# Softplus's minimum on ScalarE, and the first norm's inverse deviation in PSUM

**Trace summary.** One profiled execution on the slowest core, in us unless ns is written; L12 is line 12 of the kernel. 1 busy time (PEld: TensorE's weight loads), 2 busy tenths in 40 slices (PEclk: granted clock), 3 DMA queues, 4 the chain that ended last, 5 costly groups with the idle time before them and its releaser, 6 DMA issues. The chain is left out here.

```text
span 18471.5 us, 159079 instructions
## 1 busy us (share of the span) xinstructions
PE 14971.5 (81%) x30720; PEld 5946.6 (32%) x30720; DVE 15159.5 (82%) x13131; ACT 10796.5 (58%) x18036; POOL 15720.6 (85%) x6524
## 2 busy tenths in 40 slices
PE   6888878888788887888878888788887888878888
PEld 2333323333333333333323333333333333333333
DVE  6888868888688886888868888688886888868887
ACT  4666546665466654666546665466654666556665
POOL 5998969989699996998969989699896999969998
PEclk8989889999899998999889999899998999989999
DMA  3444434444344443444434444344443444434443
GB/s 129 139 144 147 145 110 140 144 147 147 108 140 144 149 145 109 140 144 148 145 110 139 145 147 145 109 142 145 145 145 111 141 144 147 144 110 142 142 144 128
DMA packets 739067, 2535.98 MB, mean 137 GB/s; under 512 B 77240, under 2 KB 78016, under 8 KB 721728
## 3 DMA queue, kind: packets, MB, share of 16 engines
q1 hardware_dynamic: 738112, 2527.45, 40.5%
HBM read 2376.15 MB, written 150.99 MB: 137 GB/s over the span
## 5 line engine op out<-in xcount | busy, mean ns | idle before, releaser
L888 DVE TENSOR_TENSOR_SCAN RING<-DA,HS,RING 128x512 f32<-128x512 f32 x8192 | 9988.1, 1265 | 1631.8 <-ACT DA L626 1122.1
L1172 POOL TENSOR_TENSOR RING<-RING,CS 128x1024 f32<-128x1024 f32 x4096 | 9886.0, 2425 | 1496.5 <-DVE RING L888 1166.3
L365 PE MATMUL YP<-RING,EYE 128*128 128x512 f32 x16384 | 8477.0, 649 | 1693.6 <-POOL RING L1172 1692.4
L626 ACT ACTIVATE DA<-ITEM,AN 128x512 f32<-128x512 f32 x8192 | 5563.3, 687 | 5325.3 <-DVE RING L888 5312.9
L365 PEld LDWEIGHTS YP<-RING,EYE 128*128 128x128 f32 x16384 | 3228.7, 205 | 6662.1 <-issue 3814.4
L1159 POOL TENSOR_TENSOR RING<-ITEM,BS 128x1024 f32<-128x1024 f32 x1536 | 3734.0, 2431 | 1.2
L868 DVE TENSOR_TENSOR RING<-DTP,BS 128x1024 f32<-128x1024 f32 x2560 | 3124.3, 1220 | 476.1 <-issue 277.6
L365 PE MATMUL FL<-XN,WC 128*128 128x512 f32 x4096 | 1960.5, 624 | 76.6 <-ACT XN L704 64.8
L1177 POOL TENSOR_TENSOR ITEM<-ITEM,EX 128x1024 f32<-128x1024 f32 x256 | 600.7, 2347 | 1052.7 <-ACT EX L673 1052.7
L365 PE MATMUL FL<-LS,WP 128*128 128x512 f32 x2048 | 1075.5, 661 | 319.4 <-DVE YB L900 270.6
L365 PEld LDWEIGHTS FL<-XN,WC 128*128 128x128 f32 x4096 | 819.2, 202 | 1195.9 <-issue 1053.4
(11 more groups left out here) (119 smaller groups left out, 10424.4 us busy)
## 6 DMA issues: line engine op xcount, KB each, us to landing
BS<-bc_rows SPq DMA_DIRECT2D x2048, 512.0 KB, 4.8
CS<-bc_rows SPq DMA_DIRECT2D x2048, 512.0 KB, 3.5
XR<-in_x SPq DMA_DIRECT2D x128, 1024.0 KB, 7.3
x_slices<-XR SPq DMA_DIRECT2D x64, 1024.0 KB, 8.1
XR<-x_slices SPq DMA_DIRECT2D x64, 1024.0 KB, 7.5
out<-XR SPq DMA_DIRECT2D x64, 1024.0 KB, 7.8
ITEM<-in_wqkv SPq DMA_DIRECT2D x24, 1024.0 KB, 5.5
bc_rows<-ROWS SPq DMA_DIRECT2D x256, 64.0 KB, 4.4
```

Of the source, the lines that this page charges most:

```text
L365: return pe.matmul(*a, **k)
L626: act.activation(DA[:, h, :], DT[:, i % 2, h, :], ACT.Exp, scale=AN[:, h, s:s + 1]).then_inc(dA_ready, 1)
L888: dve.tensor_tensor_scan(H[:, slot(n), h, :], DA[:, h, :], U[:, slot(n), h, :], HS[:, i % ITEMS, h, s:s + 1], ALU.mult, ALU.add).then_inc( ...
L1172: pool.tensor_tensor(G[:, slot(n)], H[:, slot(n)], CS[:, s % C_ROWS, :].unsqueeze(1).broadcast_to([P, NH, T]), ALU.mult).then_inc(g_ready, 1)
```

**Old kernel.**

| what | value |
|---|---|
| median of 3 runs | 18439.63 us (18435.99 to 18440.08) |
| the profiled execution | 18473.25 us, span 18471.5 us |
| GpSimd (POOL) busy | 15720.6 us, 85% |
| VectorE (DVE) busy | 15159.5 us, 82% |
| TensorE (PE) busy | 14971.5 us, 81% |
| ScalarE (ACT) busy | 10796.5 us, 58% |
| granted TensorE clock, mean | 0.908 |

**Task.**

```python
def layer_norm(x, g, b):
    mu = jnp.mean(x, axis=-1, keepdims=True)
    var = jnp.mean((x - mu) ** 2, axis=-1, keepdims=True)
    return (x - mu) * lax.rsqrt(var + EPS) * g + b
...
dt = jax.nn.softplus(jnp.einsum('blr,er->ble', dt, dt_proj_w) + dt_proj_b)
A = -jnp.exp(A_log)

def step(h, inp):
    dt_t, B_t, C_t, x_t = inp
    dA = jnp.exp(dt_t[:, :, None] * A)
    h = dA * h + (dt_t * x_t)[:, :, None] * B_t[:, None, :]
    y = jnp.einsum('bds,bs->bd', h, C_t)
    return (h, y)
```

**Modification.** e is kept in EX and no longer in EM. VectorE's minimum over EM is gone. In its place ScalarE takes |x| in EM, makes relu(|x| + log(1/64)), and from that exp(-r + log(1/64)), which equals min(e, 1/64). Both stand ahead of the excess at step 9 of each window. The inverse deviation of the first norm goes to the PSUM bank LP, where the variance was, in place of the SBUF tile RS; VectorE multiplies by it from there, and TensorE waits for that multiply before it writes the bank again. The second norm stays as it was.

```diff
@@ TensorE, window @@
                             if j == 3:
-                                pe.wait_ge(log1_ready, ahead + 2)
+                                pe.wait_ge(scaled1, ahead + 2)
                             xi_half(tile, w + 1, 1)
@@ ScalarE @@
             def dt_exp(tile, i):
                 act.wait_ge(relu_ready, tile * (2 * ITEMS) + 2 * i + 2)
-                act.activation(EM[:, :, :], EM[:, :, :], ACT.Exp, scale=-1.0).then_inc(e_ready, 1)
+                act.activation(EX[:, :, :], EM[:, :, :], ACT.Exp, scale=-1.0).then_inc(e_ready, 1)
+
+            def dt_small(tile, i):
+
+                act.wait_ge(e_ready, tile * ITEMS + i + 1)
+                act.activation(EM[:, :, :], EM[:, :, :], ACT.Relu, bias=LOGSMALL[:, 0:1]).then_inc(capped, 1)
+                act.wait_ge(capped, tile * ITEMS + i + 1)
+                act.activation(EM[:, :, :], EM[:, :, :], ACT.Exp, scale=-1.0,
+                               bias=LOGSMALL[:, 0:1]).then_inc(small_ready, 1)
 
             def dt_excess(tile, i):
                 act.wait_ge(e_ready, tile * ITEMS + i + 1)
-                act.activation(EX[:, :, :], EM[:, :, :], ACT.Relu, bias=NSMALL).then_inc(excess_ready, 1)
+                act.activation(EX[:, :, :], EX[:, :, :], ACT.Relu, bias=NSMALL).then_inc(excess_ready, 1)
...
-            def rstd(var, log, done, v):
+            def rstd(dst, var, log, done, v):
                 act.wait_ge(var, v)
                 act.activation(RS[:, :], LP[:, :], ACT.Ln, bias=EPSC[:, 0:1]).then_inc(log, 1)
                 act.wait_ge(log, v)
-                act.activation(RS[:, :], RS[:, :], ACT.Exp, scale=-0.5).then_inc(done, 1)
+                act.activation(dst, RS[:, :], ACT.Exp, scale=-0.5).then_inc(done, 1)
...
                         if s == 9:
+                            dt_small(tile, w + 1)
                             dt_excess(tile, w + 1)
...
                         if s == 13:
-                            rstd(var1_ready, log1_ready, rstd1_ready, ahead + 2)
+                            rstd(LP[:, :], var1_ready, log1_ready, rstd1_ready, ahead + 2)
@@ VectorE @@
-            def dt_small(tile, i):
-                dve.wait_ge(excess_ready, tile * ITEMS + i + 1)
-                dve.tensor_scalar(EM[:, :, :], EM[:, :, :], SMALL, None, ALU.min).then_inc(small_ready, 1)
-
...
                 dve.wait_ge(rstd1_ready, v)
-                dve.tensor_tensor(LV[:, :, :], LV[:, :, :], RS[:, :].unsqueeze(1).broadcast_to([P, NCH, T]),
+                dve.tensor_tensor(LV[:, :, :], LV[:, :, :], LP[:, :].unsqueeze(1).broadcast_to([P, NCH, T]),
                                   ALU.mult).then_inc(scaled1, 1)
...
                     if front:
-                        if s == 9:
-                            dt_small(tile, w + 1)
                         if s == 11:
                             dt_poly(tile, w + 1)
```

More of the change, by code:

```diff
@@ L1 @@
+import math
 from contextlib import ExitStack
@@ L104, in block_ssm_kernel @@
         SKIP, EPSC, BV16, PBF = COL[:, 30:31], COL[:, 31:32], COL[:, 32:36], COL[:, 36:40]
-        NSMALL, ONESMALL, CUBE_SHIFT, ZERO, NLOGSMALL = (COL[:, n:n + 1] for n in range(40, 45))
+        NSMALL, ONESMALL, CUBE_SHIFT, ZERO, NLOGSMALL, LOGSMALL = (COL[:, n:n + 1] for n in range(40, 46))
         ring_flat = RING.rearrange("p a h t -> p (a h t)")
@@ L151, in block_ssm_kernel @@
             sem(n) for n in ("u_dve", "u_pool", "dA_ready", "scanned", "g_ready", "state_kept", "g_summed"))
-        rows_ready, rows_stored = (sem(n) for n in ("rows_ready", "rows_stored"))
+        rows_ready, rows_stored, capped = (sem(n) for n in ("rows_ready", "rows_stored", "capped"))
         b_landed = tuple(sem(f"b_landed_{n}") for n in range(B_ROWS // 2))
@@ L758, in window @@
                     if j == 1 and ln2 and s == 0:
-                        rstd(var2_ready, log2_ready, rstd2_ready, ahead)
+                        rstd(RS[:, :], var2_ready, log2_ready, rstd2_ready, ahead)
                     if j == 2 and ln1:
@@ L811, in first_front @@
                 square(cen1_ready, sq1_ready, tile + 1)
-                rstd(var1_ready, log1_ready, rstd1_ready, tile + 1)
+                rstd(LP[:, :], var1_ready, log1_ready, rstd1_ready, tile + 1)
                 apply_norm(tile + 1, range(NCH))
@@ L820, in first_front @@
                 dt_exp(tile, 0)
+                dt_small(tile, 0)
                 dt_excess(tile, 0)
@@ L830, in last_end @@
                 square(cen2_ready, sq2_ready, tile + 1)
-                rstd(var2_ready, log2_ready, rstd2_ready, tile + 1)
+                rstd(RS[:, :], var2_ready, log2_ready, rstd2_ready, tile + 1)
             act.wait_ge(w_loaded, 16 * W_LOADS)
@@ L835, in _ @@
             act.activation(AN[:, :, :], AN[:, :, :], ACT.Exp).then_inc(an_exp, 1)
-            act.wait_ge(mean_ready, 7)
+            act.wait_ge(mean_ready, 8)
             act.activation(NLOGSMALL, ZERO, ACT.Ln, bias=ONESMALL).then_inc(logsmall_ready, 1)
@@ L1080, in first_front @@
                 scale_norm(tile + 1)
-                dt_small(tile, 0)
                 dt_poly(tile, 0)
@@ L1107, in _ @@
             dve.memset(ZERO, 0.0).then_inc(mean_ready, 1)
+            dve.memset(LOGSMALL, math.log(SMALL)).then_inc(mean_ready, 1)
             dve.memset(CUBE_SHIFT, -0.75 * CUBE).then_inc(mean_ready, 1)
```

**Forecast.** GpSimd was taken to bound the steady loop, pausing only around steps 9 to 11 for scans and ScalarE's softplus chain. Terms gave about 11 us an image, 90 us for eight, lowered to 80: 18520 us, range 18400 to 18620.

**Outcome.** The edit cost 0.63% of the run time.

The changed kernel takes 18554.89 us in the median (18551.19 to 18564.19, 4 runs) against 18439.86 us for the kernel before (18435.99 to 18441.65, 4 runs). The ratio is 1.0063, 95% interval 1.0046 to 1.0081: 115 us slower. The profiled execution has a span of 18562.1 us against 18471.5 us. The profiled execution of the kernel before was 33 us above its median (18473.25 us), so the two traces differ by 91 us and the medians by 115 us.

The account below looks back on a forecast made before the run.

Parts of the forecast that it names:

- The direction and the size: Whole kernel: slower, 18520 us, range 18400 to 18620; chance 0.6 of slower by over 0.2%.
- that discount: Eight images: terms give 90 us of loss; some was expected to be absorbed, so 80 us was said.
- The multiply would give back about 115 us, 2.05 us in 7 tiles of 8: First norm's multiply by the inverse deviation: GpSimd's product beside it falls from 4.41 to about 2.35 us.
- All 2.2 us of the two activations would show in the window that prepares the first norm (j = 2): Step 9, j = 2: ScalarE also has a square and GpSimd's sum already waits 0.31 us, so 2.2 us show.
- 1.1 us in j = 0 and 0.4 us in j = 1: Delay left: about 1.1 us in j = 0 after slack and ScalarE idle; 0.4 us in j = 1, TensorE waited for next.
- In j = 3 VectorE's pooling sum bounds the chain, and the minimum returns 0.6 us: Window j = 3: the chain is bound by VectorE's pooling sum, so the removed minimum gives back 0.6 us.
- The minimum would return something in j = 3 alone: VectorE's removed 0.67 us minimum: a return of 0.6 us credited only in j = 3, 7 times an image.
- The softplus part in all: Relu and exponential added, minimum gone, over windows j = 0 to 3: about 3.1 us more a tile.
- 8 x 3.7 = 29.6 us: First three windows of the eight images: losses of 1.1 us in j = 0, 0.4 in j = 1, 2.2 in j = 2.
- 42 x 1.05 = 44 us: Full tiles of the first seven images: about 3.1 us more a tile for softplus, 2.05 us back from the multiply.

**Why the prediction was right.**

A tile of 512 positions has four windows, j = 0 to 3, of 16 steps each. Every window prepares the next one's softplus at steps 7 to 11 and 14, j = 2 also the next tile's first norm. Softplus runs in a chain: TensorE's second input, ScalarE's split of it, ScalarE's exponential, capping and logarithm, and GpSimd's softplus sum. "The chain" below is the time from the second split to that sum, and "an interval" the time from one softplus sum to the next.

The main cause of the outcome: the two activations that ScalarE makes in place of VectorE's minimum stand at step 9 of this chain, where they leave ScalarE no pause, and delay the scan and the softplus sum behind them. Left out of the changed kernel, they took 321 us with them (18554.89 to 18233.64 us), and the chain is shorter by 312 us over all windows. Against that stand the inverse deviation in PSUM, which alone gives 131 us, and the missing minimum, which alone gives 118 us; all together the kernel is 115 us slower. With half of the two activations, and half of the exponential ahead of them, made before the second split, where ScalarE waited for TensorE, the kernel took 18255.53 us, though ScalarE was busy 181 us longer.

- **The direction and the size.** The time forecast was 18520 us, range 18400 to 18620 us, and 18554.89 us were measured. The terms added up to about 90 us, of which 10 us were taken off as likely absorbed; the loss was 115 us, so that discount went the wrong way. That the sum came so near is in part luck: the terms below have errors that offset each other.
- **The multiply would give back about 115 us, 2.05 us in 7 tiles of 8.** The inverse deviation in PSUM alone gave 131 us, 14% more. The mechanism is as read: an f32 multiply with two SBUF operands beside a GpSimd product took 4.20 us on VectorE and the product 4.41 us; with one operand in PSUM they took 2.26 and 2.36 us, and GpSimd's 1536 products of that line fell from 3734.0 to 3619.6 us busy, 114 us, almost the whole gain, since GpSimd has no pause there to absorb it. The first multiply of each image, with no GpSimd product beside it, took 2.29 us with both operands in SBUF. The specifications in the Trainium skill, GPSIMD Engine Reference, section Specifications, say that GpSimd's SBUF interfaces are shared with VectorE, with contention against VectorE instructions with two SBUF inputs; this case's trace agrees, by the numbers just given.
- **All 2.2 us of the two activations would show in the window that prepares the first norm (j = 2).** Right: the chain there went from 12.34 to 14.57 us.
- **1.1 us in j = 0 and 0.4 us in j = 1.** The chain grew by 0.87 us in both. Neither term fits its interval in a full tile. With the softplus part alone (the two activations in, the minimum gone, the inverse deviation still in SBUF) the interval that ends in j = 0 is 0.27 us shorter and the one that ends in j = 1 is 1.57 us longer. For j = 1 the step was that TensorE is waited for next, which would hide more than half of the delay; the opposite happened, and this is the most mis-sized term: ScalarE waits 3.82 us for TensorE's softplus input there, not 3.13 us, so 0.7 us came on top of the chain's 0.87 us. Why TensorE is later there was not settled. In the first windows of an image, where 0.84 us and 0.39 us were lost, the terms come near.
- **In j = 3 VectorE's pooling sum bounds the chain, and the minimum returns 0.6 us.** The chain did shrink by 0.6 us (15.53 to 14.93 us), but in the tile compared the interval that ends there stayed at 68.0 us with the softplus part alone, so nothing was gained there. And the last image has no pooling of a following one: there the chain in j = 3 grew by 0.87 us (11.90 to 12.77 us), which the forecast did not treat apart.
- **The minimum would return something in j = 3 alone.** That is 0.6 us in 7 tiles of 8, 34 us in all. With VectorE's minimum left out of the kernel before and nothing in its place, the kernel took 118 us less: the minimum stood between two scans in j = 0 and j = 1 too, where the chain is 0.38 us shorter without it. The two activations were under-priced as well, about 237 us by the other terms against 321 us measured. The two errors have opposite signs.
- **The softplus part in all.** Its terms come to 203 us, and it costs 269 us when it is made alone; the tile compared lost 3.4 us, against 3.1 us forecast. This cost and the gain in PSUM were both forecast too small, with opposite signs, and their errors offset each other in part. Made together they cost 115 us, not the 138 us of the two single runs, a difference that lies within the 95% intervals.
- **Where the loss lies.** In the profiled executions, the softplus sums divide the 90.6 us of longer span by place. The first three windows of the images lost 30 us (179.65 to about 183.4 us in each image), and the terms give 8 x 3.7 = 29.6 us. The full tiles of the first seven images lost 24.5 us (272.33 to 272.92 us each), where the terms give 42 x 1.05 = 44 us. The six full tiles of the last image lost 22 us (265.17 to 268.90 us each), where they give 6 us. The stretches from one image to the next lost the remaining 14 us, for 8 us by the terms. So a full tile in the steady loop costs almost what it did, and the place that the forecast missed is the last image. Its chain in j = 3 explains 6 us of the 22; for the rest no cause was shown.

The section Rules for kernel authors of the page ScalarE: Activation LUTs in the Trainium skill says to use VectorE for relu and min. Here the trace agrees in price (0.67 us for the minimum, 1.13 + 1.15 us for the pair), and the runs agree for the place where the change put them. With half of the pair and of the first exponential ahead of a wait, the kernel with both on ScalarE took 18255.53 us, below the 18316.73 us of the one that keeps the minimum on VectorE; but that one did not have half of its exponential moved, so the two do not compare the minimum's engine alone.

**What to carry to other kernels.**

Price an operation that moves to a less busy engine by the chain it enters, not by that engine's share: ScalarE was at 58%, and the 2.28 us of it cost 2.2 us of the chain in j = 2, 1.25 us in j = 0 and j = 1 and nothing in j = 3, on average 1.25 us a window (321 us over 256 windows). The pause was one step earlier, in front of the input that the chain waits for, and whatever part of the work doesn't need that input can be put there. Price what leaves the busy engine in the same way, window by window: the minimum of 0.67 us was worth 118 us, and 34 us were forecast. And where GpSimd works without a pause, look for VectorE operations with two SBUF operands beside it: their stretch shows in GpSimd's rows as one product of 4.41 us among those of 2.35 us. The one-operand minimum stretched the product beside it too, to 2.73 us, but GpSimd idled right behind it, so that cost nothing here.

**What was not expected of the hardware.**

The tile length of the same kernel takes a few fixed values. In the kernel before, most full tiles of the first seven images, from the softplus sum of j = 2 to the next one, take about 273 us and 8 of 42 about 270 us; with the inverse deviation in PSUM alone all 42 take about 269.6 us. In the kernel before the interval behind j = 2 (the one with the multiply) took 68.0 us at a mean granted TensorE clock of 0.90 in 22 of 49 cases, and 67.1 us at 0.93 to 1.00 in 23. Windows view of the kernel before (start:end, length, busy us and instructions of PE, PEld, DVE, ACT, POOL, then granted clock, DMA share, GB/s), in two tiles, at the same place of the tile (80 to 88 and 88 to 96 us into a tile of 273.1 us, 78 to 86 and 86 to 94 us into one of 270.4 us; both are counted here from the softplus sum of j = 1):

```profile
7827.15:7835.15 8.00, 3.48 (x9) 1.10 (x8) 8.00 (x6) 5.80 (x12) 8.00 (x5) 1.00 0.34 118
7835.15:7843.15 8.00, 7.41 (x10) 2.67 (x10) 7.85 (x6) 3.76 (x8) 8.00 (x3) 0.58 0.39 131
```

```profile
5793.16:5801.16 8.00, 3.46 (x8) 1.16 (x7) 8.00 (x6) 5.74 (x12) 8.00 (x5) 1.00 0.32 107
5801.16:5809.16 8.00, 7.67 (x15) 2.86 (x14) 7.76 (x6) 3.82 (x7) 8.00 (x3) 0.79 0.38 131
```

TensorE is busy 3.5 us of the first 8 in both; behind that pause the mean granted clock is 0.58 in the one and 0.79 in the other, a mix of its two levels, 1.2 and 2.4 GHz, and 10 matmuls fall into the stretch in place of 15. The interval of the tile in which this lies took 68.02 us at a mean clock of 0.90 in the one and 67.08 us at 0.96 in the other, and the one ahead of it 72.87 us at 0.92 and 70.77 us at 0.96. The page TensorE: Matmul & The Clock Gate of the Trainium skill, in its Part 1 on the HAM clock gate, says that the clock is binary and goes down after idle time; the trace agrees with both levels and with the fall behind the pause.

This may be a part of why a saving of 2.05 us on GpSimd turned into 3.4 us of a tile (273.07 to 269.67 us): the interval with the multiply ran at a mean clock of 0.95, from 0.90. But it is not shown, and some rows speak against it. Of the extra 1.3 us, 1.03 us lie in the next interval, whose clock is 0.87 in both. With the softplus part alone the interval behind j = 2 had a clock of 0.95 too and still took 68.00 us. And over the whole span the mean granted clock is 0.908 in the kernel before and with the inverse deviation in PSUM alone. No run changed the clock by itself.
